# Second norm and routing of a mixture moved into the attention before it and into the mixture, for a two-layer transformer kernel

## What was changed

The tokens keep the sequence's order through the first attention and the first mixture: `x_tok` is the one input tile, also for the first norm (the second load of x, in own order, is gone), and the move of the attention's output to the own order is gone. The first four tiles' projection with `wo`, sum, norm, transposes, halves, logits and routing become a chain of items (TA, WO, RS, NM, TX, LG, SG, 13 of RT) that `mixed_order` places in the first attention once at most 6 score units are left; the sigmoid there is made from ScalarE's Exp and VectorE's reciprocal. The phase `norm2` is gone. The mixture begins with the first half's gate products and with its routing weights at hand; the last four tiles' projection, sum, norm, logits and routing run on the engines between the first half's units. The move to the own order is made of the mixture's output rows, by VectorE: six operations of 128x256 between the second half's units and four after the last sum. The second half's routing is picked up at unit 27 instead of 16. Some scratch tiles of later phases now lie in tiles that are free by then.

```diff
+        x_halves = keep("x_halves", [P, 2, T], F16)
+        xh, xl = x_halves[:, 0, :], x_halves[:, 1, :]
+        begun = keep("first_weight_halves", [P, KT // 2, 2, E], F16)
...
-                norm_phase(nc, phase("norm2", scope), x_tok, KT, w, xnT, bank, halves=(xh, xl, score),
-                           attention=(attn_first, w["wo"]))
...
+        x_own = keep("x_own", [P, KT, C], F32)
+        with ExitStack() as scope:
+            moe_phase(nc, phase("moe1", scope), w, x_tok, KT, xh, xl, None, wh, wl, bank,
+                      loads=(second_loaded, [(w[k], second[k][0]) for k in second]),
+                      over=[phases[n] for n in ("norm1", "project1", "attention1")], begun=(begun, attn_first, x_own))
...
-                sp.dma_start(x_tok[:, :, :], x_own_order.rearrange("(t p) c -> p t c", p=P)).then_inc(later_loaded, 16)
...
+        if chain_at is None and len(todo) - given <= ahead and turned_back > after:
+            chain_at = dve
...
+    ROUTE_STEPS = 13
+    aside_of_tail = [("PE", ("TA", 0, 0, 0), 0.45, 0.7), ("PE", ("WO", 0, 0, 0), 0.9, 2.2), ("POOL", ("RS", 0, 0, 0), 0, 1.1),
+                     ("DVE", ("NM", 0, 0, 0), 0, 1.3), ("PE", ("TX", 0, 0, 0), 0.45, 2.1), ("PE", ("LG", 0, 0, 0), 0.9, 0.4),
+                     ("ACT", ("SG", 0, 0, 0), 0, 0.4)]
+    aside_of_tail += [("DVE", ("RT", s, 0, 0), 0, 0.8) for s in range(ROUTE_STEPS)]
+    order = mixed_order(todo, timed, S_BANKS, ST_BANKS, PROBS, len(plan.units(0)), 4.2, 0.0, aside_of_tail, NG - 1, 6)
...
+                if kind == "TA":
+
+                    pe.wait_ge(slot_free, number["ON", NG - 1, 0, 0] + 1)
+                    for t in range(HALF):
+                        last = nc.tensor.transpose(at[:, t * P:(t + 1) * P], attn[:, t].rearrange("p g h d -> p (g h d)"),
+                                                   ident[:, :])
+                    last.then_inc(slot_full, 1)
...
+                elif kind == "WO":
+
+                    pe.wait_ge(slot_free, number["TA", 0, 0, 0] + 1)
+                    for t in range(HALF):
+                        last = nc.tensor.matmul(at[:, t * P:(t + 1) * P], attnT[:, t * P:(t + 1) * P], w["wo"][:, :],
+                                                start=True, stop=True)
...
-        def own_order(pool, g):
...
+                elif kind == "SG":
+
+                    act.wait_ge(slot_free, number["LG", 0, 0, 0] + 1)
+                    nc.scalar.activation(score[:, :, :], score[:, :, :], ACT.Exp).then_inc(power_ready, 1)
...
-            def own_order_of_last(dve):
...
+            def statistics(n):
+
+                rows = x_tok[:, 0:HALF, :].rearrange("p t c -> p (t c)")
+                dve.wait_ge(biased, 1)
+                nc.vector.tensor_tensor(rows, rows, slot_bank(n), ALU.add).then_inc(slot_free, 1)
+                dve.wait_ge(slot_free, n + 1)
+                for t in range(HALF):
+                    nc.vector.bn_stats(stats[:, t, :], x_tok[:, t, :]).then_inc(stat_ready, 1)
+                for t in range(HALF):
+
+                    dve.wait_ge(stat_ready, t + 1)
+                    nc.vector.bn_aggr(mv[:, t, :], stats[:, t, :]).then_inc(stat_ready, 1)
+                dve.wait_ge(stat_ready, 2 * HALF)
+                nc.vector.tensor_scalar(ve[:, 0, :], mv[:, :, 1], EPS, None, ALU.add).then_inc(var_ready, 1)
...
+            def split_normed(n):
+
+                nc.vector.tensor_copy(xnT[:, :], slot_bank(n)).then_inc(xnT_ready, 1)
+                nc.vector.tensor_scalar(xh[:, 0:BANK], slot_bank(n), XS, None, ALU.mult).then_inc(high_ready, 1)
+                dve.wait_ge(high_ready, 1)
+                nc.vector.scalar_tensor_tensor(out=xl[:, 0:BANK], in0=slot_bank(n), scalar=XS, in1=xh[:, 0:BANK],
+                                               op0=ALU.mult, op1=ALU.subtract).then_inc(slot_free, 1)
...
+            def route():
+
+                dve.wait_ge(power_ready, 1)
+                routing.link(dve, nc.vector.tensor_scalar(score[:, :, :], score[:, :, :], 1.0, None, ALU.add))
+                routing.link(dve, nc.vector.reciprocal(score[:, :, :], score[:, :, :]))
+                yield
+                yield from routing.steps(dve, score, weight_halves)
...
+                if kind == "RS":
+
+                    pool.wait_ge(preset, 2)
+                    pool.wait_ge(var_ready, 1)
+                    nc.gpsimd.tensor_tensor(ve[:, 2, :], ve[:, 0, :], ve[:, 1, :], ALU.pow).then_inc(rstd_ready, 1)
...
+class Routing:
+
+
+    SG, SE, BIG = 8 - TOPG, 8 - TOPK, 1e30
...
+    def steps(self, dve, score, halves):
+
+        vector, tiles = self.nc.vector, self.tiles
...
-    TURN = UNITS // 2
+    TURN = 27
     OUTPUT = LAG + 2
+    FIRST_TURN = 0 if begun else 2
+    WO_AT, SUM_AT, RSTD_AT, NORM_AT, TX_AT, LOW_AT, LOGITS_AT, SCORE_AT, ROUTE_AT = 1, 2, 4, 6, 8, 9, 10, 11, 12
+    MOVE_AT = OUTPUT + 3
...
+            def turn_attention():
+                for t in range(per):
+                    last = nc.tensor.transpose(behind[:, t * P:(t + 1) * P],
+                                               attn_tok[:, per + t].rearrange("p g h d -> p (g h d)"), ident[:, :])
+                last.then_inc(attn_turned, 1)
+
+            def project_attention():
+                pe.wait_ge(attn_ready, 1)
+                for t in range(per):
+                    last = nc.tensor.matmul(behind[:, t * P:(t + 1) * P], attnT[:, t * P:(t + 1) * P], w["wo"][:, :],
+                                            start=True, stop=True)
+                last.then_inc(out_ps, 1)
...
+            def sum_rows():
+
+                dve.wait_ge(out_ps, 1)
+                rows = x_tok[:, per:2 * per, :].rearrange("p t c -> p (t c)")
+                nc.vector.tensor_tensor(rows, rows, bank(ACC + 1)[:, 0:width], ALU.add).then_inc(summed, 1)
+                dve.wait_ge(summed, 1)
+                for t in range(per):
+                    nc.vector.bn_stats(stats[:, t, :], x_tok[:, per + t, :]).then_inc(stat_ready, 1)
...
+            def move(to, j, factor, to_add=None):
+
+                nonlocal moves
+                moves += 1
+                rows = x_tok[:, j * OWN:(j + 1) * OWN, :].rearrange("p t c -> p (t c)")
+                by = w["factors"][:, factor:factor + 1]
+                if to_add is None:
+                    made = nc.vector.tensor_scalar(to, rows, by, None, ALU.mult)
+                else:
+                    made = nc.vector.scalar_tensor_tensor(out=to, in0=rows, scalar=by, in1=to_add, op0=ALU.mult, op1=ALU.add)
+                made.then_inc(moved, 1)
...
+            def own_order_of_first():
+
+                dve.wait_ge(added, 1)
+                move(partial[:, 0, :], 0, SEL)
+                move(partial[:, 1, :], 1, UNSEL + 1)
                 yield
+                move(partial[:, 2, :], 0, SEL + 2)
+                move(partial[:, 3, :], 0, SEL + 3)
                 yield
+                dve.wait_ge(moved, 2)
+                move(partial[:, 4, :], 1, SEL + 1, partial[:, 0, :])
+                move(place(1), 0, SEL + 1, partial[:, 1, :])
+
+            def own_order_of_second():
+
+                dve.wait_ge(added, 2)
+                dve.wait_ge(moved, 6)
+                move(partial[:, 5, :], 2, SEL + 2, partial[:, 4, :])
+                move(place(2), 2, UNSEL + 2, partial[:, 2, :])
+                move(place(3), 3, UNSEL + 3, partial[:, 3, :])
+                dve.wait_ge(moved, 7)
+                move(place(0), 3, SEL + 3, partial[:, 5, :])
...
-            for n, _ in enumerate(route(0)):
-                if n == EARLY_STEPS:
-                    shared(0)
+            if begun:
+                nc.vector.memset(ve[:, 1, :], -0.5).then_inc(preset, 1)
+                shared(0)
+            else:
+                for n, _ in enumerate(route()):
+                    if n == EARLY_STEPS:
+                        shared(0)
             for u, (p, k) in enumerate(units):
                 if u % UNITS == OUTPUT + 1 and k:
                     add_sums(k - 1)
@@ -1902,16 +2137,30 @@
                     shared(u)
                 elif u:
                     weighted(u)
-                if u == 3 and k + 1 < chunks:
-                    steps = route(k + 1)
-                if 3 <= u < UNITS and k + 1 < chunks:
-                    next(steps, None)
+                if begun:
+                    if u == SUM_AT:
+                        sum_rows()
+                    if u == SUM_AT + 1:
+                        variances()
+                    if u == NORM_AT:
+                        normalise()
+                    if u == LOW_AT:
+                        low_half()
+                    if u == ROUTE_AT:
+                        steps = route()
+                    if ROUTE_AT <= u < UNITS:
+                        next(steps, None)
+                    if u == UNITS + MOVE_AT:
+                        steps = own_order_of_first()
+                    if u >= UNITS + MOVE_AT:
+                        next(steps, None)
```

(164 more changed lines are left out.)

273 lines of the change are left out of this document (154 added, 119 removed).

## The computation

```python
x = x + attn_a(_layernorm(x), ...)   # (2, 1024, 128), 16 heads of 8, causal, latent k and v
x = x + ffn(_layernorm(x), ...)      # mixture
x = x + attn_b(_layernorm(x), ...)   # decayed scores, 16 heads
x = x + ffn(_layernorm(x), ...)      # mixture again, the same weights

# ffn: 64 experts of 64, 8 groups of which 4 are kept, 6 experts of a token, a shared expert of 128
shared = silu(x @ sg_w.T) * (x @ su_w.T) @ sd_w.T
scores = sigmoid(x @ gate_w.T) + gate_bias
group_scores = scores.reshape(T, G, E // G).max(axis=-1)
_, sel_groups = top_k(group_scores, TG)
...
topk_w, topk_i = top_k(masked_scores, K)
topk_w = topk_w / (topk_w.sum(axis=-1, keepdims=True) + 1e-08)
h = silu(einsum('th,eih->eti', x, eg_w)) * einsum('th,eih->eti', x, eu_w)
routed = einsum('eti,ehi,te->th', h, ed_w, comb)
```

## Baseline

| | us |
|---|---|
| median of 3 runs | 527.36 |
| lowest, highest | 526.46, 527.82 |
| the profiled execution's own time | 527.36 |
| span of its slowest core, from the first to the last instruction | 525.3 |
| spans of its eight cores | 520.4 to 525.3 |
| PE busy in the span | 438.6 (84%) |
| DVE busy | 345.5 (66%) |
| ACT busy | 308.1 (59%) |
| POOL busy | 204.3 (39%) |

### Profiler output for the unedited kernel

How to read it: one execution, slowest core, us unless ns; L and a number is a source line. 1 busy time by engine, 2 the same in 40 slices (tenths; PEclk the granted TensorE clock), 3 DMA queues, 4 the chain that set the end, 5 groups by cost and what they waited for, 6 DMA issues and landing times. The chain is left out here.

```text
span 525.3 us, 8086 instructions; the slowest of 8 cores (520.4 to 525.3 us)
## 1 busy us (share of the span) xinstructions
PE 438.6 (84%) x2619; PEld 210.7 (40%) x2619; DVE 345.5 (66%) x953; ACT 308.1 (59%) x562; POOL 204.3 (39%) x264
## 2 busy tenths in 40 slices
PE   1967998999988587999999999948548888866996
PEld 0322443233322452444444444424223444433885
DVE  5389899898920466995665666645787788026564
ACT  2765885598998163555555555535605875844564
POOL 9014355043964212455555555542400110201564
PEclk9986999799999756999999999987875999995998
DMA  5434221212100018000000000000100000000000
GB/s 128 127 98 108 72 77 32 60 38 55 46 2 0 2 34 213 1 1 1 1 0 2 1 1 0 0 2 0 19 22 1 2 0 1 3 0 2 1 2 10
DMA packets 12633, 15.32 MB, mean 29 GB/s; under 512 B 2448, under 2 KB 11152, under 8 KB 12272
## 3 DMA queue, kind: packets, MB, share of 16 engines
q1 hardware_dynamic: 12592, 14.81, 11.3%
HBM read 13.06 MB, written 0.13 MB: 25 GB/s over the span
## 5 line engine op out<-in xcount | busy, mean ns | idle before, releaser
L1920 POOL TENSOR_TENSOR hl_moe<-hidden_moe,hh_moe 128x512 f16<-128x512 f32 (+1 forms) x99 | 98.9, 999 | 100.3 <-ACT hh_moe L1766 99.2
L1766 ACT ACTIVATE hh_moe<-hidden_moe 128x512 f16<-128x512 f32 (+1 forms) x99 | 55.4, 559 | 83.1 <-DVE hidden_moe L1886 81.7
L1886 DVE TENSOR_TENSOR hidden_moe<-ps,gated_moe 128x512 f32<-128x512 f32 (+1 forms) x96 | 57.9, 603 | 61.9 <-DVE gated_moe L1878 48.0
L1086 ACT ACTIVATE prob_attention<-ps 128x512 f32<-128x512 f32 x144 | 74.9, 603 | 23.4 <-PE ps L1034 23.1
L1595 PE MATMUL ps<-xl,wh 128*128 128x512 f16 (+1 forms) x198 | 71.4, 361 | 1.7 <-PEq L225 1.7
L1596 PE MATMUL ps<-xh,wl 128*128 128x512 f16 (+1 forms) x198 | 71.4, 361 | 0.0
L1597 PE MATMUL ps<-xh,wh 128*128 128x512 f16 (+1 forms) x198 | 71.1, 359 | 0.0
L1009 PE MATMUL ps<-k_stack,q_stack 128*128 128x512 f16 (+1 forms) x192 | 56.3, 367 | 9.4 <-DVE half_max_attention L1176 4.5
L1176 DVE CUSTOM_DVE_ANT_0 junk_attention<-ps,w_causal 128x512 bf16<-128x512 f32 (+3 forms) x128 | 54.8, 484 | 5.4 <-PE ps L1009 5.1
L1878 DVE SCALAR_TENSOR_TENSOR gated_moe<-ps,act_g_moe 128x512 f32<-128x512 f32 (+1 forms) x96 | 57.0, 594 | 0.6 <-PE ps L1597 0.2
L1784 ACT ACTIVATE act_g_moe<-ps 128x512 f32<-128x512 f32 (+1 forms) x99 | 50.5, 511 | 5.7 <-PE ps L1597 5.7
(11 more groups left out here) (170 smaller groups left out, 695.0 us busy)
## 6 DMA issues: line engine op xcount, KB each, us to landing
raw_weights_attention<-in_experts SPq DMA_DIRECT2D x33, 192.0 KB, 2.7
w_pick<-in_pick SPq DMA_DIRECT2D x1, 1024.0 KB, 12.7
q_stack<-q_flat SPq DMA_DIRECT2D x16, 64.0 KB, 2.0
w_k_decay<-in_k_decay SPq DMA_DIRECT2D x1, 960.0 KB, 11.7
w_b_wu<-in_b_wu SPq DMA_DIRECT2D x1, 864.0 KB, 8.1
x_first<-in_x SPq DMA_DIRECT2D x2, 256.0 KB, 3.7
x_tok<-in_x_own_order SPq DMA_DIRECT2D x1, 512.0 KB, 14.5
q_stack<-max_neg_attention SPq DMA_DIRECT2D x32, 1.0 KB
```

The lines of the kernel that those rows point to most:

```text
L1086: nc.scalar.activation(prob[:, n % PROBS, i, 0:width], bank(S_BANKS + t % ST_BANKS)[:, 0:width], ACT.Exp, scale=scale).then_inc(exp_done, 1)
L1766: nc.scalar.activation(hh[:, u % RING, :], hidden[:, u % RING, :], ACT.Copy).then_inc(high_done, 1)
L1886: nc.vector.tensor_tensor(hidden[:, u % RING, :], turn_bank("P", u)[:, 0:width], gated[:, u % RING, :], ALU.mult)\
L1920: nc.gpsimd.tensor_tensor(hl[:, u % RING, :], hidden[:, u % RING, :], hh[:, u % RING, :], ALU.subtract)\
```

## Measured

New time over old: 0.9651, so faster.

The changed kernel takes 508.54 and 509.18 us where the kernel before takes 526.46 to 527.82: a ratio of 0.9651, 95% interval 0.9626 to 0.9675, some 18.4 us less. The range of the prediction, 510.0 to 520.5, begins just above it.

A forecast was written before the change was run, and what follows sets the result against it. Between the first attention and first mixture a serial chain, not an engine, was taken to bound the kernel. The terms -17 - 3 + 3 + 3 + 2 = -12 us led to 515.3 us, range 510.0 to 520.5.

The forecast's parts named there:

- The main cause: Between first attention and first mixture: the serial norm phase leaves the path, about 17 of 18.2 us go, about 1.3 stays.
- the start of the mixture: At the mixture's first products: the wait for routing weights goes, 3 us less in all, as the low clock remains.
- a low clock behind the handover: Mixture's first products: they still run at the low clock, because PE idles around the handover; no size of its own.
- The attention's tail: In the first attention's last steps: the first half's chain adds 3 us, with stalls.
- The second half's chain inside the mixture: In the first mixture, which PE bounds: the second half's projection, logits and transposes add 3 us.
- The move to own order behind the last sum: Behind the mixture's last sum: the own-order move returns as four operations, about 2 us on the path.
- The way to the other side: VectorE and PE wait for chain items in fixed order; tail and mixture each stretch 8 us, about 529; slower: chance 0.03.
- each 3: The two added terms of 3 us: one for the attention's tail, one for the mixture.

## Review

### Why the time fell by more than predicted

**The main cause, as forecast.** A norm phase and a routing stood as a serial chain between two stages that PE bounds, and now run beside them. The attention's last output and the mixture's first product are 1.6 us apart instead of 18.75: 17.15 us, beside 18.4 that the whole time fell by. With nothing undone but this (the first half's chain put behind the attention again, the moves and the second load still gone, the second half's chain still between the mixture's units) the kernel took 526.84 us, beside a median of 527.39 before the change. So without the overlap of the first half's chain nothing of the gain is left. What the dropped moves and the dropped load bring by themselves no run isolates; the move that stood ahead of the norm phase is about 2.3 us of the 18.75 (174.16 to 176.45), and comes back as 2.1 us behind the last sum.

**The step that failed: the start of the mixture.** The prediction counted 3 us for the end of the wait for the routing weights, which is the 3.04 us that PE's row shows ahead of their turn, and expected the low clock to remain. This term of its sum had the right sign and was three times too small. From its first product to its last sum the mixture took 156.35 us before and 150.15 after, although 3.45 us of work were moved into it (without the second half's chain the stage took 146.7). The term was thus about 9.7 us, not 3. Most of it is the routing: put back at the mixture's start in the changed kernel, it made the stage 8.9 us longer, and 8.75 on a core that was at full clock up to the wait. The wait in PE's row was only the rest of the delay. VectorE's chain ended 9.97 us after the mixture's first product; the three units' gate and up products that PE could do ahead of it are 18 matmuls, 3.9 us at the 0.2155 us of the full clock, and they filled 7 us only because the clock was 0.50 for most of them. The rows of the kernel before, core 2:

```profile
201.84 0.43 DVE L1860 TENSOR_TENSOR weight_halves_moe<-score,weight_halves_moe 128x256 f16<-128x256 f32 x1
202.32 0.61 PE L1712 MATMUL ps<-w_ident_h,weight_halves_moe 128*128 128x128 f16 x4 [3.04 <-DVE weight_halves_moe L1860]
203.62 0.61 PE L1721 MATMUL ps<-comb_moe,w_pick 128*128 128x512 f16 x1 [0.69 <-ACT comb_moe L1770]
...
208.62 0.38 PE L1596 MATMUL ps<-xh,wl 128*128 128x512 f16 x1
```

As an estimate from these rows: 9.97 less 3.9, then 1.3 for the turn of the weights and the copy that PE waits for (202.32 to 203.62), then 2.4 for twelve products that took 5.0 us up to 208.62 where full clock takes 2.6, make 9.8 us, beside the 9.65 measured.

**The clock was mostly hidden, and followed the waits.** In the kernel before, with matmuls that nobody reads put where PE waited, the granted clock was 1.00 from the attention's end into the mixture, and the mixture's stage lost only 1.5 us (about 2.7 without what the added matmuls themselves held up), the whole kernel 3.4: 524.02 us. PE reached the same wait earlier, and VectorE's chain ended it 9.95 us after the first product as before. With the first half's chain put behind the attention, where the mixture starts at 0.50 with no routing to wait for, the low clock alone cost its stage 1.05 us (151.2 against 150.15). The prediction also expected a low clock behind the handover; after the change it was 1.00 on all eight cores between 175 and 180 us, where PE's idle times are 0.80 and 0.95 us long instead of 3.50 and more; before, it was 0.50 to 0.56 there, and these are the idle times of core 2:

```profile
177.01 1.94 PE L314 MATMUL ps<-w_ident,attn_tok 128*128 128x128 f32 x8 [3.50 <-PEq L972]
...
185.59 2.48 PE L339 MATMUL ps<-w_ident,xn_norm 128*128 128x128 f32 x8 [3.62 <-ACT xn_norm L356]
```

The Trainium skill ("TensorE: Matmul & The Clock Gate", Part 1: The HAM clock gate) says that TensorE's clock passes at half rate by default and at full rate when the engine has recently been busy; by that rule, the traces agree: 0.50 behind the long idle stretches before, 1.00 where they are gone.

**The attention's tail.** The prediction counted 3 us for the chain's matmuls and stalls in it. The chain costs 3.25 us (137.4 against 134.15 with the chain behind), but the stage grew by 1.65 only, as it also lost 1.6 us against before. What went from it besides is GpSimd's and VectorE's move of the attention's output; that the moves' absence is what brings the 1.6 us was not isolated from the changed order of the steps.

**The second half's chain inside the mixture.** Counted as 3 us, it costs 3.45: without it PE is busy for 2.5 us less and idle for 1.0 less in the stage. So the size holds, but not all of it is PE's own work: ahead of the logits PE waits 0.9 us for VectorE. A further 0.5 us, for the turn of the last four tiles, stands ahead of the mixture's first product.

**The move to own order behind the last sum.** Counted as 2 us, measured 2.1: four operations on VectorE between the last sum and the next norm.

**The way to the other side** had both stages stretched by 8 us, for a time of 529. The tail grew by 1.65 us and the mixture shrank. The number was also wrong by the prediction's own terms: 8 in place of each 3 gives 525.4.

**The sum.** -17.15 for the handover, +1.65 in the tail, -6.2 in the mixture, +2.1 for the move make -19.6; the medians of the cores' spans differ by 19.25 and the time of the slowest core by about 18.4. With 9.7 in place of the 3 for the mixture's start the forecast of 515.3 us would have been 508.6; the other misses are small, 1.35 us less than counted in the tail and 0.45 more in the mixture. Of the -6.2, the routing's 8.9 and the second chain's 3.45 leave 0.75 us that no run isolates. In the kernel with the routing put back 0.9 us of the second chain's matmuls fell into the wait (180.06 to 180.95 on core 2), which can account for it.

### What to carry to other kernels

A wait that a trace shows is only what is left of a delay after the waiting engine has used up what it could do ahead of it; where that work ran at a reduced clock, its price is the time of the releasing chain less that work at full clock. So take the time from the stage's start to the release, subtract the matmuls done in it at the full clock's rate, and add what stands behind the wait: the turn, the copy and the low clock.

A serial chain on a second engine between two stages that a first engine bounds can be cut in two: half beside the tail of the stage ahead, where the second engine has run out of work, and half beside the stage behind. Here that took 17.15 us out of the handover; the first engine paid 3.25 us for the half in the tail and 3.45 for the half in the mixture, its own instructions and short waits for the second engine. The granted clock stayed at 1.00 over the handover.

### What the hardware showed

The same short idle stretches around a handover can leave the clock up on one core and not on another. With the routing put back, PE idled for 0.80 and 1.02 us there on all eight cores, and core 2 dropped to 0.66 in the window from 175 to 180 us; the other seven stayed at 1.00. So did all eight of the changed kernel, with 0.80 and 0.95 us, and all eight of the kernel before with added matmuls, with 0.80 and 1.07 and fifteen matmuls between them. What set core 2 apart is open. Its first eight products start 0.43 us apart, and then 0.22. It cost that core little, since the routing still ended the wait: its stage took 159.16 us, that of core 3, at 1.00 up to the wait, 158.92.

```profile
175.00:180.00 5.00, 4.68 (x16) 2.20 (x17) 4.13 (x29) 2.87 (x4) 0.15 (x2) 0.66 0.55 151
```

For a stretch VectorE carried a full second load beside products that PE ran without a gap: in the changed kernel, core 7, between 185 and 190 us it was busy for 4.86 of 5 us and PE for 5.00.

```profile
185.00:190.00 5.00, 5.00 (x25) 2.27 (x24) 4.86 (x15) 2.60 (x5) 2.58 (x3) 1.00 1.02 238
```
